# A gated-linear-attention layer on one core: attention-v turned to channel-major, half-tile sums in rows, the one-hot by fp32r products

## The chip, the core and the metric

The kernel runs on one core of a Trainium2 chip. The metric is the device time of one execution in microseconds (us). The core's engines work beside each other and wait for each other by semaphores: TensorE (PE; its weight loads are PEld), VectorE (DVE), ScalarE (ACT), GpSimd (POOL), and SyncE (SP), which only issues DMAs here.

## What is computed

Eight sequences of 1024 rows and 512 channels pass two blocks, each added to its input. In short form:

```python
x = x + xattn(layernorm(x), ctx)       # W_in product + a decayed running sum over ctx rows
x = x + ffn(layernorm(x))

def ffn(x):                            # H = 8 heads, DK = DV = 64, 4 experts, chunks of 64 rows
    q1, k1, v = x @ Wq * scale, x @ Wk, x @ Wv
    q2, k2 = x @ Wqa @ Wqb * scale, softmax(x @ Wka @ Wkb)
    gk1, gk2 = log_sigmoid(x @ Wg1a @ Wg1b + bg1) / 16, log_sigmoid(x @ Wg2a @ Wg2b + bg2) / 16
    e = softmax(x @ We); mask = one_hot(argmax(e)); rw = e * mask
    o = chunk_gla(q1, k1, v, gk1) + sum_over_experts(chunk_gla(q2 * rw, k2 * rw, v, gk2 * mask))
    g = x @ Wga @ Wgb
    o = o * rsqrt(mean(o * o) + EPS) * norm_w * silu(g)
    return o @ Wo

def chunk_gla(q, k, v, gk):            # per chunk of 64 rows, with a state S per head
    g = cumsum(gk); qg, kg = q * exp(g), k * exp(-g)
    o = tril(qg @ kg.T) @ v + qg @ S
    S = S * exp(g_last) + (k * exp(g_last - g)).T @ v
```

## The kernel before, in words

The 8192 rows are cut into 64 tiles of 128 rows, and a tile holds two chunks ("half-tiles", j = 0 and 1). The order of work is written out by hand: each engine has a function `step(i, u)` that lists its instructions, and each waits by `at(engine, semaphore, tile)` for what it reads or overwrites. A step works on three tiles at once: a = i is in the first block, b = i - 1 gets its projections and gates, c = i - 2 gets attention, norm and the output product. The steps are run by a loop that holds two of them.

PE's step, in order: the low-rank products of b (`low`), the turn of xs of a, the scores of c (`attention`), the turn of `low_tok`, the query product (with the one-hot's transpose in the middle, L816), the gate products (`gates`), the square of the one-hot (L824, bf16), the key product, `up`. Then, for c: `own` (L746, attention weights times v), `dense` (L753, queries times state), `routed` in two halves (L761, four experts, into pair_r and pair_a). Then the cumulative gate products of b (L850 to L856), the value product of b (wv, L725 to L727), the product with `w_depool` (L874), the expert states' updates (L881), the product with w_in, the half-tile sums of the gates (L892, L895), the dense state's update (L902), six turns (L719), the scores of k2 (L740), and the output product (L937 to L941).

- Products of float32 operands run as two passes (x16 in the trace for 8 matmuls); the projections use pairs of fp32r parts (`_hi`, `_lo`).
- PSUM is four pairs of banks: pair_z is banks 0 and 1, pair_o banks 4 and 2, pair_a banks 5 and 6, pair_r banks 7 and 3. `rows(j)` is the half of the partitions that belongs to j.
- `own` and `dense` leave their result row-major in pair_o: `att1` (or `q1_t`) is the stationary operand with 128 columns, `v` (or `state`) the moving one with 64, and j selects the bank.
- `half_r` holds two columns (one for each half-tile), `z2_half` eight (half-tile times expert). For the sums, each 128 channels of the gates are a stationary operand and these few columns the moving one; hi and lo parts, four channel groups and two gates make 16 products. ACT takes the exponential of the result into `dec` (L639, L642).
- DVE adds the routed parts of o by eight operations (L1212, L1214) and then adds pair_o as a ninth (L1221). PE's wv product waits for the first four (`summed(pe, c, NE)`), since it overwrites pair_r, and the product with w_depool for all nine (`summed(pe, c)`).
- DVE computes, for b: `sig` (L1148, the negated gate g), `gate_l` (L1150), then masks and factors, `g_silu` (L1182), `gate_l` again (L1185, after ACT's exponential and logarithm L585 and L587), the maximum and difference of k2 (L1191, L1194), and for a `w_depool` (L1200, a product of two SBUF tiles; the tile's name in the trace is decay_w).
- ACT computes the sigmoid of g by three steps (L579 to L583) ahead of gate_l's two; `sig` is the tile `q2`.
- POOL computes the parts `gate_lo` (L458), `kt1` (L466), the state's decays (L436, L488) and copies x1 to x1_late (L450).

Of the kernel before, what the change touches and what calls it, by code (L numbers as in the profile page):

```python
# [17 lines left out]
ALU = mybir.AluOpType  # L18
ACT = mybir.ActivationFunctionType
# [12 lines left out]
NE = 4  # L32
# [14 lines left out]
def xattn_ffn(nc, x, ctx_in, lens, w_in, b_in, g_res, g_init, wq, wk, wv, wqa, wqb, wka, wkb,  # L47
# [14 lines left out]
    with stack:  # L62
# [3 lines left out]
        def sem(name):  # L66
# [7 lines left out]
        ident = sb("ident", [P, P])  # L74
# [70 lines left out]
        onehot = sb("onehot", [P, NE])  # L145
# [4 lines left out]
        onehot_t = sb("onehot_t", [NE, P], BF16)  # L150
# [3 lines left out]
        half_r = sb("half_r", [P, 2], F32R)  # L154
        z2_half = sb("z2_half", [P, 2, NE], F32R)
# [7 lines left out]
        sig = q2  # L163
# [7 lines left out]
        resid = e1m  # L171
        e2p = sb("e2p", [P, D])
# [4 lines left out]
        kt2 = sb("kt2", [P, D])  # L177
        q1_t = sb("q1_t", [P, PAIRS, P])
# [13 lines left out]

        ones, mean_of, mean_of_q = mask2[:, 0, :], mask2[:, 1, :], dist[:, :]
# [34 lines left out]
            consts_made consts_selected weights_in weights_rounded lens_in small_in lens_float lens_turned lens_summed  # L228
            prologue_step means_made centred g_scaled counts_ready w_in_turned hot_ready hot_used totals_ready tables_ready
# [9 lines left out]
            gt1_made gt2_made dec_made gt1_exped gt2_exped dec_exped dec_kept  # L239
            qt1_made qt2_made k2d_made kt1_made kt2_made  # L240
            q1_turned k1_turned q2_turned k2_turned up_hi_made q1_t_made k1_t_made q2_t_made k2_t_made 
            a1_made a2_made a1_masked a2_masked state_first o_base_made o_half_made o_made o_sum o_sq_made kv0_made kv1_made kvd_made kv0_added kv1_added
# [110 lines left out]
        def _(pool):  # L353
# [9 lines left out]
            g.memset(ident[:, :], 0.0)  # L363
# [26 lines left out]
            then(g.affine_select(out=ident[:, :], in_=ident[:, :], compare_op=ALU.not_equal, fill=1.0, base=0,  # L390
# [31 lines left out]
            def step(i, u):  # L422
                a, b, c = i, i - 1, i - 2
                pa, pb, pc = u, 1 - u, u
                if live(a):
# [5 lines left out]
                    g.tensor_tensor(rs_a[:, :], var_a[:, :], minus_half[:, 0:2], ALU.pow).then_inc(s["a_rs"], 1)  # L431
                if live(c):
# [906 lines left out]
```

## Time and profile before

| | |
|---|---|
| Median of 3 runs (lowest to highest) | 2415.89 us (2415.39 to 2416.46) |
| The profiled execution: time, span | 2414.96 us, 2413.2 us |
| PE busy | 2309.7 us, 96% of the span |
| DVE, ACT, POOL busy | 83%, 53%, 50% |
| Granted clock of PE, mean over the span | 0.989 |

The span is the time from the first to the last instruction in the trace. Matmuls are pipelined, and their modelled durations overlap, so a busy share near 100% says that PE always has work, not that no time is lost. The time from the start of one piece of work to the start of the next is what that piece costs. The chain of work shows it directly: each piece there is followed back to what released it.

### The profile page before, as it was taken

Reading aid. Unit: us, or ns where it says so; the run is one execution under the profiler, and the core shown is the slowest. Engines: PE = TensorE matmul, PEld = TensorE weight load, DVE = VectorE, ACT = ScalarE, POOL = GpSimd, SP = SyncE. Lnnn points to the kernel's source line nnn. Section 1 sums busy time; section 2 is a strip of 40 time slices with the busy share of each in tenths; the row PEclk is TensorE's granted clock in tenths of the full one; section 3 lists DMA queues with packets and bytes.
Section 4 is the critical chain, followed back from the end, with each engine's and each line's share of the span. In section 5 each row is a group of like instructions: output and inputs, shape, how many; then the busy total and the mean of one; then the engine's idle time right before and its main releaser. Section 6 shows DMA issues by size and latency. Waiting matters only on the chain.

```text
span 2413.2 us, 49186 instructions
## 1 busy us (share of the span) xinstructions
PE 2309.7 (96%) x16303; PEld 1799.7 (75%) x16303; DVE 1994.5 (83%) x4397; ACT 1276.8 (53%) x2519; POOL 1215.8 (50%) x940
## 2 busy tenths in 40 slices
PE   3499999999999999999999999999999999999998
PEld 2377787777777777777777778777777777777776
DVE  6678888888888888888888888888888888888885
ACT  2255555555555555555555555555555555555553
POOL 3245545544555555545555554554455555555553
PEclk9799999999999999999999999999999999999998
DMA  4233233233233223223323323323323322322320
GB/s 128 31 40 28 40 43 31 35 43 43 24 42 43 24 41 43 25 40 43 26 39 43 26 39 43 30 35 43 42 24 42 43 24 41 43 25 40 43 13 14
DMA packets 45041, 91.10 MB, mean 38 GB/s; under 512 B 9108, under 2 KB 9204, under 8 KB 45016
## 3 DMA queue, kind: packets, MB, share of 16 engines
q1 hardware_dynamic: 39968, 89.20, 29.5%
q10 hardware_dynamic: 5048, 1.59, 0.3%
q8 instruction: 13, 0.21, 0.0%
q14 instruction: 12, 0.10, 0.0%
HBM read 57.22 MB, written 16.78 MB: 31 GB/s over the span
## 4 chain that ended last, share of the span: by engine, by line
PE 53%; DVE 25%; ACT 10%; issue 10%; DVEq 1%; POOL 0%; SPq 0%; DMA 0%; ACTq 0%; POOLq 0%
PE pair_r L725 6%; PE pair_r L727 5%; PE pair_r L726 5%; PE pair_a L881 5%; DVE o L1214 4%; DVE att L1132 3%; PE pair_o L937 3%; PE pair_a L740 3%; ACT gate_l L587 3%; PE pair_o L938 2%; ACT gate_l L585 2%; PE pair_o L941 2%; PE pair_o L895 2%; PE pair_o L874 2%; PE pair_r L719 2%
## 5 line engine op out<-in xcount | busy, mean ns | idle before, releaser
L458 POOL TENSOR_TENSOR gate_lo<-gate_l,gate_hi 128x512 fp32r<-128x512 f32 x128 | 163.9, 1302 | 261.3 <-ACT gate_hi L604 261.3
L431 POOL TENSOR_TENSOR rs_a<-var_a,minus_half 128x2 f32<-128x2 f32 x64 | 45.2, 706 | 407.1 <-DVE var_a L1113 407.1
L632 ACT ACTIVATE v_e<-pair_r,onehot_rs 128x512 f32<-128x512 f32 x256 | 155.2, 690 | 31.0 <-PE pair_a L881 31.0
L484 POOL TENSOR_TENSOR rs<-var,minus_half 128x1 f32<-128x1 f32 x64 | 37.3, 583 | 248.3 <-DVE var L1292 248.3
L555 ACT CAST xhat_hi<-pair_o 128x512 fp32r<-128x512 f32 x64 | 37.5, 586 | 232.8 <-PE pair_o L719 232.8
L488 POOL TENSOR_TENSOR state<-state,dec 128x1280 f32<-128x1280 f32 x64 | 149.4, 2334 | 2.8 <-DVE state L1274 2.8
L436 POOL TENSOR_TENSOR state<-state,dec_first 128x1280 f32<-128x1280 f32 x64 | 149.6, 2337 | 0.3
L474 POOL TENSOR_TENSOR o<-o,g_silu 128x512 f32<-128x512 f32 x64 | 81.5, 1273 | 125.4 <-ACT q L624 125.4
L746 PEld LDWEIGHTS pair_o<-v,att 128*128 128x128 f32 x1024 | 121.3, 191 | 25.4 <-issue 23.8
L624 ACT ACTIVATE q<-o 128x512 f32<-128x512 f32 x64 | 40.4, 631 | 184.8 <-DVE e1p L1230 169.4
L476 POOL TENSOR_TENSOR o_rs<-o_var,minus_half 128x8 f32<-128x8 f32 x64 | 128.8, 2012 | 6.8
L746 PE MATMUL pair_o<-v,att 128*128 128x64 f32 x1024 | 130.2, 279 | 1.5 <-DVE att L1132 1.4
L881 PE MATMUL pair_a<-v_e,kt 128*64 128x256 f32 x1024 | 126.1, 389 | 3.5 <-DVE o L1221 3.5
L466 POOL TENSOR_TENSOR kt<-k,e1m 128x512 f32<-128x512 f32 x64 | 83.7, 1307 | 90.1 <-ACT e1m L614 90.1
L881 PEld LDWEIGHTS pair_a<-v_e,kt 128*64 128x64 f32 x1024 | 68.5, 138 | 79.8 <-issue 48.5
L725 PE MATMUL pair_r<-wv_hi,xn_hi 128*128 128x512 f32 x256 | 108.7, 425 | 20.0 <-DVE o L1214 20.0
L725 PE MATMUL pair_r<-wq_hi,xn_hi 128*128 128x512 f32 x256 | 111.4, 435 | 0.0
L576 ACT ACTIVATE q<-pair_r,rs 128x512 f32<-128x512 f32 x64 | 44.1, 688 | 126.5 <-PE pair_r L727 126.5
L725 PE MATMUL pair_r<-w_in_hi,xhat_hi 128*128 128x512 f32 x256 | 108.9, 425 | 0.0
L937 PE MATMUL pair_o<-wo_hi,xhat_hi 128*128 128x512 f32 x256 | 108.2, 423 | 0.7 <-ACT xhat_hi L658 0.7
L725 PE MATMUL pair_r<-wk_hi,xn_hi 128*128 128x512 f32 x256 | 107.5, 420 | 0.0
L1313 DVE TENSOR_TENSOR x_late<-pair_o,x_late 128x512 f32<-128x512 f32 x64 | 44.3, 692 | 71.1 <-PE pair_o L941 71.1
(396 smaller groups left out, 8124.4 us busy)
## 6 DMA issues: line engine op xcount, KB each, us to landing
ctx<-in_ctx SPq DMA_DIRECT2D x64, 512.0 KB, 3.6
xs<-in_x SPq DMA_DIRECT2D x64, 256.0 KB, 3.7
depool_last<-depool SPq DMA_DIRECT2D x64, 256.0 KB, 11.1
out<-x_late SPq DMA_DIRECT2D x64, 256.0 KB, 2.0
ctx<-in_L_xattn_W_in SPq DMA_DIRECT2D x1, 1024.0 KB, 6.3
q<-in_L_ffn_Wq SPq DMA_DIRECT2D x2, 256.0 KB, 7.7
state<-in_L_ffn_Wo SPq DMA_DIRECT2D x4, 128.0 KB, 8.7
b_in_s<-in_L_xattn_b_in ACTq DMA_DIRECT2D x1, 256.0 KB
```

Source lines behind the costliest of these rows:

```text
L436: g.tensor_tensor(state[:, :, :, :], state[:, :, :, :], dec_first[:, pc, :, :].unsqueeze(3).to_broadcast([P, PAIRS, SLOTS, DK]), ALU.mult) ...
L458: g.tensor_tensor(gate_lo[:, z, :], gate_l[:, z, :], gate_hi[:, z, :].bitcast(F32), ALU.subtract).then_inc(s[lo], 1)
L476: g.tensor_tensor(o_rs[:, :], o_var[:, :], minus_half[:, :], ALU.pow).then_inc(s["o_rs_made"], 1)
L488: g.tensor_tensor(state[:, :, :, :], state[:, :, :, :], dec[:, pc, 1, :, :].unsqueeze(3).to_broadcast([P, PAIRS, SLOTS, DK]), ALU.mult).th ...
L632: last = sc.mul(v_e[:, e, :], bank[3][:, :], onehot_rs[:, e:e + 1])
L725: mm(dst, x_hi[:, k, :], w_hi[:, k, :], start=(k == 0), stop=False)
L726: mm(dst, x_hi[:, k, :], w_lo[:, k, :], start=False, stop=False)
L727: return mm(dst, x_lo[:, k, :], w_hi[:, k, :], start=False, stop=(k == KC - 1))
L746: mm(pair_o[:, j, pr * DK:(pr + 1) * DK], att1[:, j, pr, :], v[:, pc, head_cols(pr, j)], start=(pr == 0), stop=False, skip_group_check=True)
L881: last = mm(bank[bk][rows(j), which * NE * DK:(which + 1) * NE * DK], kt2[:, hd], v_e[:, :, hd], start=True, stop=True)
L937: mm(bank[2][:, :], o_t_hi[:, k, :], wo_hi[:, k, :], start=(k == 0), stop=False)
L1214: last = ve.scalar_tensor_tensor(part, one, onehot_late[:, pc, e:e + 1], part, ALU.mult, ALU.add)
```

## The change

Four things change together.

- `own` and `dense` exchange their operands: v (or the state) is the stationary operand with 64 columns, att1 (or q1_t) the moving one with 128. The result is channel-major and lies in bank 4 alone, half-tile j on its 64 partitions. ACT copies it to SBUF (`o_base_t`, in e1p's space), PE turns it back by four transposes into bank 4, and DVE's ninth sum reads it from there. The waits for res_made and silu_made inside `own` go; `state_first` is now awaited ahead of it.
- The half-tile sums exchange their operands too: `half_r` and `z2_half` are padded to 2 x 5 columns and are the stationary operand, the gates move with 512 columns. Four products leave 10 rows in bank 2. ACT takes their exponential (`dec_rows`, in k1's space), PE turns them by four transposes, ACT copies the result to `dec`.
- The one-hot is kept as fp32r. It is turned by a product with an fp32r identity instead of a transpose, and the turned one is squared in fp32r instead of bf16.
- The order around this moves. DVE makes gate_l's negation before g's, `g_silu` after e1p's product, `w_depool` after the eight sums. ACT does the sigmoid's steps later, around the exponentials of the cumulative gates; `sig` uses x1's space, so DVE waits for x1_moved, and POOL copies x1 to x1_late before the state's decay. ACT's exponential `decay_w` moves behind that of k2.

On PE, the place between `up` and the wv product (before, then after; names are output tile <- operands):

```order
L769 MATMUL pair_a<-w_up_hi,up_lo 128x512 x2
L746 MATMUL pair_o<-v,att 128x64 x8
L753 MATMUL pair_o<-state,q_t 128x64 x8
L761 MATMUL pair_r<-state,q_t 128x4x64 x4
L761 MATMUL pair_a<-state,q_t 128x4x64 x4
L850 MATMUL pair_z<-gate_hi,cum_mat 128x512
```

```order
L774 MATMUL pair_a<-w_up_hi,up_lo 128x512 x2
L751 MATMUL pair_o<-att,v 64x128 x8
L758 MATMUL pair_o<-q_t,state 64x128 x8
L766 MATMUL pair_r<-state,q_t 128x4x64 x4
L766 MATMUL pair_a<-state,q_t 128x4x64 x4
L722 MATMUL pair_o<-ident_r,e1p 128x128 x4
L852 MATMUL pair_z<-gate_hi,cum_mat 128x512
```

Own and dense keep their places with outputs of 64 x 128, and a turn of e1p (o_base_t) stands ahead of the cumulative products.

On PE, the place of the half-tile sums, from the last four of the sixteen products before, and from all four of them after:

```order
L892 MATMUL pair_o<-half_r,gate_hi 128x2
L892 MATMUL pair_o<-half_r,gate_lo 128x2
L895 MATMUL pair_o<-z_half,gate_hi 128x8
L895 MATMUL pair_o<-z_half,gate_lo 128x8
L902 MATMUL pair_o<-v,kt 64x64 x8
L719 MATMUL pair_a<-ident,e2p 128x128 x4
L719 MATMUL pair_z<-ident,kt 128x128 x4
L719 MATMUL pair_r<-ident,e1p 128x128 x4
L719 MATMUL pair_o<-ident,kt 128x128 x4
L719 MATMUL pair_r<-ident,q 128x128 x4
```

```order
L895 MATMUL pair_o<-gate_hi,half_r 10x512
L896 MATMUL pair_o<-gate_lo,half_r 10x512
L895 MATMUL pair_o<-gate_hi,z_half 10x512
L896 MATMUL pair_o<-gate_lo,z_half 10x512
L902 MATMUL pair_o<-v,kt 64x64 x8
L722 MATMUL pair_a<-ident_r,e2p 128x128 x4
L722 MATMUL pair_z<-ident_r,kt 128x128 x4
L722 MATMUL pair_r<-ident_r,e1p 128x128 x4
L722 MATMUL pair_o<-ident_r,kt 128x128 x4
L921 MATMUL pair_o<-ident_r,k 128x10 x4
L722 MATMUL pair_r<-ident_r,q 128x128 x4
```

The four products write 10 rows, and their turn (L921; k holds dec_rows) stands behind that of kt1.

On DVE, the place from fac_q to the ninth sum, with what each waits for:

```order
L1178 TENSOR_SCALAR fac_q<-fac 128x1 [waits q2_copied,fac_made]
L1182 TENSOR_TENSOR g_silu<-pair_o,q 128x512 [waits o_gated_made,sig_made]
L1185 SCALAR_TENSOR_TENSOR gate_l<-gate_l,pair_z 128x1024 [waits z_ln]
L1191 TENSOR_REDUCE k_max<-pair_a 128x8 [waits k2_summed,k2d_made,k2_made]
L1194 TENSOR_TENSOR k_exp<-pair_a,k_max 128x512 [waits a2_made,k2_maxed]
L1200 TENSOR_TENSOR decay_w<-decay_w,in_past 128x128 [waits dep_made,decay_made,past_made]
L1212 TENSOR_SCALAR o<-pair_r,onehot_late 128x2x128 [waits o_half_made,o_n_made]
L1214 SCALAR_TENSOR_TENSOR o<-pair_r,onehot_late,o 128x2x128 [waits o_sum] x3
L1212 TENSOR_SCALAR o<-pair_a,onehot_late 128x2x128 [waits o_made,o_n_made]
L1214 SCALAR_TENSOR_TENSOR o<-pair_a,onehot_late,o 128x2x128 [waits o_sum] x3
L1221 TENSOR_TENSOR o<-o,pair_o 128x512 [waits o_sum,o_base_made]
```

```order
L1187 TENSOR_SCALAR fac_q<-fac 128x1 [waits q2_copied,fac_made]
L1190 SCALAR_TENSOR_TENSOR gate_l<-gate_l,pair_z 128x1024 [waits z_ln]
L1196 TENSOR_REDUCE k_max<-pair_a 128x8 [waits k2_summed,k2d_made,k2_made]
L1199 TENSOR_TENSOR k_exp<-pair_a,k_max 128x512 [waits a2_made,k2_maxed]
L1211 TENSOR_SCALAR o<-pair_r,onehot_late 128x2x128 [waits o_half_made,o_n_made]
L1213 SCALAR_TENSOR_TENSOR o<-pair_r,onehot_late,o 128x2x128 [waits o_sum] x3
L1211 TENSOR_SCALAR o<-pair_a,onehot_late 128x2x128 [waits o_made,o_n_made]
L1213 SCALAR_TENSOR_TENSOR o<-pair_a,onehot_late,o 128x2x128 [waits o_sum] x3
L1220 TENSOR_TENSOR decay_w<-decay_w,in_past 128x128 [waits dep_made,decay_made,past_made]
L1225 TENSOR_TENSOR o<-o,pair_o 128x512 [waits o_sum,o_base_turned]
```

g_silu has left this place, w_depool's product (decay_w) stands behind the eight sums, and the ninth waits for the turn instead of for `dense`.

The core of the diff:

```diff
-                def own(pr, j):
-
-                    mm(pair_o[:, j, pr * DK:(pr + 1) * DK], att1[:, j, pr, :], v[:, pc, head_cols(pr, j)],
-                       start=(pr == 0), stop=False, skip_group_check=True)
...
-                            last = mm(pair_o[:, j, pr * DK:(pr + 1) * DK], q1_t[rows(j), pr, :], state[rows(j), pr, 0, :],
+                            mm(bank[4][rows(j), pr * P:(pr + 1) * P], v[:, pc, head_cols(pr, j)], att1[:, j, pr, :],
+                               start=(pr == 0), stop=False, skip_group_check=True)
...
+                            last = mm(bank[4][rows(j), pr * P:(pr + 1) * P], state[rows(j), pr, 0, :], q1_t[rows(j), pr, :],
                                       start=False, stop=True, skip_group_check=True)
...
-                            te.transpose(bank[0][0:NE, 0:P], onehot[:, :], ident[:, :]).then_inc(s["hot_turned"], 1)
+                            mm(bank[0][0:NE, 0:P], onehot[:, :], ident_r[:, :], start=True, stop=True).then_inc(s["hot_turned"], 1)
...
-                    for pr in range(PAIRS):
-                        own(pr, 0)
-                    at(pe, s["res_made"], c - 1)
-                    at(pe, s["silu_made"], c + 1)
-                    for pr in range(PAIRS):
-                        own(pr, 1)
                     at(pe, s["state_first"], c)
+                    own()
                     dense().then_inc(s["o_base_made"], 1)
...
                     routed(1, pair_a).then_inc(s["o_made"], 1)
+                    at(pe, s["o_base_t_made"], c)
+                    turn(4, o_base_t).then_inc(s["o_base_turned"], 1)
...
-                    for k in range(KC):
-                        for gate, first in ((gate_hi, True), (gate_lo, False)):
-                            mm(bank[2][:, 2 * k:2 * k + 2], gate[:, 0, k * P:(k + 1) * P], half_r[:, :],
-                               start=first, stop=not first)
-                        for gate, first in ((gate_hi, True), (gate_lo, False)):
-                            last = mm(bank[2][:, 8 + 8 * k:16 + 8 * k], gate[:, 1, k * P:(k + 1) * P],
-                                      z2_half[:, :, :].rearrange("p j e -> p (j e)"), start=first, stop=not first)
+                    at(pe, s["silu_made"], b)
+                    for z, sums in ((0, half_r), (1, z2_half)):
+                        sums = sums[:, :, :].rearrange("p j s -> p (j s)")
+                        mm(bank[2][0:2 * SLOTS, :], sums, gate_hi[:, z, :], start=(z == 0), stop=False)
+                        last = mm(bank[2][0:2 * SLOTS, :], sums, gate_lo[:, z, :], start=False, stop=(z == 1))
...
+                    at(pe, s["dec_rowed"], b)
                     turn(4, kt1[:, pb]).then_inc(s["k1_turned"], 1)
+                    for k in range(KC):
+                        last = te.transpose(bank[2][:, 2 * SLOTS * k:2 * SLOTS * (k + 1)], dec_rows[:, k * P:(k + 1) * P],
+                                            ident[0:2 * SLOTS, 0:2 * SLOTS])
+                    last.then_inc(s["dec_turned"], 1)
```

On ACT the sigmoid's steps and the new copies:

```diff
-                    at(act, s["g_neg"], b)
-                    sc.activation(sig[:, :], sig[:, :], ACT.Exp).then_inc(s["g_exp"], 1)
...
+                if live(c):
+                    at(act, s["o_base_made"], c)
+                    at(act, s["q1_turned"], c)
+                    sc.copy(o_base_t[:, :], bank[4][:, :]).then_inc(s["o_base_t_made"], 1)
...
+                    at(act, s["kt1_made"], b)
+                    sc.activation(dec_rows, bank[2][0:2 * SLOTS, :], ACT.Exp).then_inc(s["dec_rowed"], 1)
...
+                    at(act, s["dec_turned"], b)
+                    at(act, s["state_made"], b - 2)
+                    at(act, s["dec_kept"], b - 2)
+                    sc.copy(dec[:, pb, :, :, :], bank[2][:, 0:2 * PAIRS * SLOTS].rearrange("p (a j s) -> p j a s", a=PAIRS, j=2))\
+                        .then_inc(s["dec_exped"], 1)
```

## Rows read from the trace of the kernel before

**Rows 1.** The page's first part: busy us, share, instructions of each engine.

```profile
PE 2309.7 (96%) x16303; PEld 1799.7 (75%) x16303; DVE 1994.5 (83%) x4397; ACT 1276.8 (53%) x2519; POOL 1215.8 (50%) x940
```

**Rows 2.** Stretch: length, busy of PE, PEld, DVE, ACT, POOL, clock, DMA, GB/s.

```profile
1000.00:2000.00 1000.00, 989.93 (x7043) 774.99 (x7042) 842.69 (x1872) 551.58 (x1091) 518.19 (x391) 1.00 0.30 36
```

**Rows 3.** The chain of work, one tile's pieces: start us, us, piece.

```profile
1200.36 0.44 PE pair_z L719 x4
...
1202.55 1.09 PE pair_a L740 x16
...
1204.07 0.23 PE pair_o L938
...
1206.71 0.12 PE pair_z L726
...
1228.56 1.88 PE pair_a L881 x16
...
1235.08 0.61 PE pair_o L902 x16
```

**Rows 4.** PE's timeline: start us, us, line, operation, tiles, stationary, moving, count.

```profile
1218.03 2.00 PE L746 MATMUL pair_o<-v,att 128*128 128x64 f32 x16
1219.96 1.11 PE L753 MATMUL pair_o<-state,q_t 64*128 64x64 f32 x16
1220.90 1.09 PE L761 MATMUL pair_r<-state,q_t 64*128 64x256 f32 x8
1221.94 1.14 PE L761 MATMUL pair_a<-state,q_t 64*128 64x256 f32 x8
1223.00 0.51 PE L850 MATMUL pair_z<-gate_hi,cum_mat 128*128 128x512 f32 x1
...
1223.81 0.51 PE L856 MATMUL pair_z<-gate_lo,cum_mat 128*128 128x512 f32 x1
1224.63 0.50 PE L725 MATMUL pair_r<-wv_hi,xn_hi 128*128 128x512 f32 x1 [0.32 <-DVE o L1214]
...
1227.54 1.02 PE L874 MATMUL pair_o<-ctx,decay_w 128*128 128x512 f32 x2
...
1233.24 0.17 PE L892 MATMUL pair_o<-half_r,gate_hi 128*128 128x2 f32 x1
...
1235.01 0.69 PE L902 MATMUL pair_o<-v,kt 128*64 128x64 f32 x16
```

**Rows 5.** Who waited for whom: us in total, times, longest.

```profile
PE pair_r L725 <- DVE o L1214: 20.0, 63, 0.3
```

**Rows 6.** DVE's timeline in the same tile.

```profile
1214.49 0.68 DVE L1148 TENSOR_SCALAR q<-pair_o 128x512 f32<-128x512 f32 x1
...
1218.03 0.15 DVE L1178 TENSOR_SCALAR fac_q<-fac 128x1 f32<-128x1 f32 x1
...
1219.25 1.22 DVE L1185 SCALAR_TENSOR_TENSOR gate_l<-gate_l,pair_z 128x1024 f32<-128x1024 f32 x1 [0.45 <-ACT gate_l L587]
...
1221.71 0.91 DVE L1200 TENSOR_TENSOR decay_w<-decay_w,in_past 128x128 f32<-128x128 f32 x1
1222.55 0.47 DVE L1212 TENSOR_SCALAR o<-pair_r,onehot_late 128x256 f32<-128x256 f32 x1
...
1226.57 0.69 DVE L1221 TENSOR_TENSOR o<-o,pair_o 128x512 f32<-128x512 f32 x1
```

**Rows 7.** POOL's timeline in the same tile.

```profile
1211.83 2.34 POOL L436 TENSOR_TENSOR state<-state,dec_first 128x1280 f32<-128x1280 f32 x1
...
1221.20 2.56 POOL L458 TENSOR_TENSOR gate_lo<-gate_l,gate_hi 128x512 fp32r<-128x512 f32 x2 [3.96 <-ACT gate_hi L604]
1225.17 1.30 POOL L466 TENSOR_TENSOR kt<-k,e1m 128x512 f32<-128x512 f32 x1 [1.42 <-ACT e1m L614]
```

**Rows 8.** ACT's timeline in the same tile.

```profile
1218.16 1.06 ACT L587 ACTIVATE gate_l<-gate_l 128x1024 f32<-128x1024 f32 x1
...
1221.03 0.61 ACT L605 CAST gate_hi<-gate_l 128x512 fp32r<-128x512 f32 x1
```

More of the change, by code:

```diff
@@ L171, in xattn_ffn @@
         resid = e1m
+        o_base_t = e1p
         e2p = sb("e2p", [P, D])
@@ L388, in then @@
                 pool.wait_ge(s["consts_selected"], done)
[L390 removed]
+            then(g.affine_select(out=ident_0, in_=ident_0, compare_op=ALU.not_equal, fill=1.0, base=0,
                             pattern=[[-1, P]], channel_multiplier=1))
@@ L591, in step @@
                     sc.mul(k1[:, :], bank[3][:, :], rs2[:, pb:pb + 1]).then_inc(s["k1_copied"], 1)
+                    at(act, s["k2_made"], b)
+                    at(act, s["facq_made"], b)
+                    at(act, s["qt2_made"], b - 1)
+                    sc.mul(q2[:, :], bank[6][:, :], fac_q[:, 0:1]).then_inc(s["q2_copied"], 1)
+                    at(act, s["l_made"], b)
+                    at(act, s["dec_made"], b - 1)
+                    sc.copy(gate_hi[:, 0, :], gate_l[:, 0, :]).then_inc(s["l_hi1_made"], 1)
+                    sc.copy(gate_hi[:, 1, :], gate_l[:, 1, :]).then_inc(s["l_hi2_made"], 1)
+                if live(c):
+                    at(act, s["o_base_made"], c)
+                    at(act, s["q1_turned"], c)
+                    sc.copy(o_base_t[:, :], bank[4][:, :]).then_inc(s["o_base_t_made"], 1)
+                if live(b):
+                    at(act, s["k2_subbed"], b)
+                    sc.activation(k2_exp[:, :], k2_exp[:, :], ACT.Exp).then_inc(s["k2_exped"], 1)
                 if live(a):
@@ L596, in step @@
                 if live(b):
-                    at(act, s["k2_made"], b)
-                    at(act, s["facq_made"], b)
-                    at(act, s["qt2_made"], b - 1)
-                    at(act, s["silu_made"], b)
-                    sc.mul(q2[:, :], bank[6][:, :], fac_q[:, 0:1]).then_inc(s["q2_copied"], 1)
-                    at(act, s["l_made"], b)
-                    at(act, s["dec_made"], b - 1)
-                    sc.copy(gate_hi[:, 0, :], gate_l[:, 0, :]).then_inc(s["l_hi1_made"], 1)
-                    sc.copy(gate_hi[:, 1, :], gate_l[:, 1, :]).then_inc(s["l_hi2_made"], 1)
-                    at(act, s["k2_subbed"], b)
-                    sc.activation(k2_exp[:, :], k2_exp[:, :], ACT.Exp).then_inc(s["k2_exped"], 1)
+                    at(act, s["g_neg"], b)
+                    sc.activation(sig[:, :], sig[:, :], ACT.Exp).then_inc(s["g_exp"], 1)
+                    at(act, s["g_exp"], b)
+                    sc.activation(sig[:, :], sig[:, :], ACT.Ln, bias=1.0).then_inc(s["g_ln"], 1)
                     at(act, s["gt1_made"], b)
                     at(act, s["q1_turned"], b - 1)
+                    at(act, s["o_base_turned"], b - 1)
                     at(act, s["kt1_made"], b - 1)
@@ L687, in _ @@
                 last.then_inc(s["hot_used"], 1)
-            pe.wait_ge(s["counts_ready"], 1)
-            mm(bank[4][:, 0:NT], ones, bound[:, 0:NT], start=True, stop=True).then_inc(s["totals_ready"], 1)
+            pe.wait_ge(s["count_input_made"], B + 1)
+            mm(bank[4][:, 0:NT], ones, bound[:, 0:NT], start=True, stop=True).then_inc(s["sums_made"], 1)
             pe.wait_ge(s["weights_in"], 16 * WEIGHTS)
@@ L1230, in step @@
                     ve.tensor_tensor(e1p[:, :], q1[:, :], e1p[:, :], ALU.mult).then_inc(s["qt1_made"], 1)
+                    at(dve, s["sig_made"], b)
+                    at(dve, s["o_gated_made"], b - 2)
+                    ve.tensor_tensor(g_silu[:, pb, :], bank[2][:, :], sig[:, :], ALU.mult).then_inc(s["silu_made"], 1)
                 if live(c):
```

104 lines of the change are left out of this document (49 added, 55 removed).

## The prediction

> **What bounds the kernel now.** I read the page's head first, then the busy time by stretch, then one tile in the middle of the run on each engine, then the chain. TensorE (PE) is busy 2309.7 of 2413.2 us, 96%; no other engine is above 83% [rows 1]. Between 1000 and 2000 us it is busy 989.9 of 1000 at a granted clock of 1.00 (2.4 GHz) [rows 2], and neither end has room for more than a few us. So one tile costs what PE needs for it, and a price on PE is taken from start to start of neighbouring pieces, not from the modelled durations, which overlap. What busy time hides is a stall: L856 starts at 1223.81, a 512-column product takes 0.23 on the chain [rows 3], so wv's L725 could start at 1224.04; it starts at 1224.63 [rows 4]. That is 0.59 us; the waits give the releaser, DVE's L1214, 63 times [rows 5]. A term of 0.1 us a tile is 6.4 us over 64 tiles.
>
> **Why PE stalls there.** Before wv may overwrite pair_r, DVE must have finished the four sums of the first half of o. They start with L1212, at 1222.55, although routed(0) has ended on PE by 1221.94 (the next piece starts) [rows 4, 6]. In between stands L1200, a 128x128 product that takes 0.91 us, from 1221.71 to 1222.62 [rows 6]. POOL's two gate_lo products run at that time, the first from 1221.20 for half of 2.56 us, so to 1222.48 [rows 7]: DVE's product of two SBUF tiles ends 0.14 after it. I read this as DVE being kept out while POOL works. L1200 itself is late because DVE reached it late: L1185 began at 1219.25 only when ACT's L587 had ended at 1219.22 [rows 6, 8].
>
> **The change on PE, per tile.**
> Own and dense together take from 1218.03 to 1220.90: 1.93 + 0.94 = 2.87 us [rows 4]. Own's operands are swapped: 16 passes with 64 weight columns and 128 moving ones, two output halves side by side. The rows have that form with 64 moving columns (L902, 16 passes in 0.61) and 256 (L881, 1.88) [rows 3]; in a straight line 128 gives 0.61 + 1.27/3 = 1.03. Bounds: 0.61, and 1.88, twice the pace, if the halves did not overlap. Dense becomes 16 passes of 64 rows by 64 weight columns, 128 moving. The nearest row is L740 (64 rows, 128 weight columns, 128 moving, two row halves at once): 1.09 [rows 3], against 0.94 now. Bounds 0.94 and, halves one after the other, 2 x 1.09 = 2.18. There is one more change of array layout: L850 to L856 takes 0.81 for three products that cost 0.23 each, so a change costs 0.12 [rows 3, 4]. The turn of o_base_t adds four transposes, 0.44 [rows 3]. Sum 1.03 + 1.09 + 0.12 + 0.44 = 2.68, a gain of **0.19**.
> The half-tile sums now take from 1233.24 to 1235.01, 1.77 us: 16 products of 2 or 8 moving columns, each with its own 128-column weights [rows 4]. They become four products of 512 columns, 4 x 0.23, a layout change of 0.12, and four transposes, at most 0.44 and at least 4 x 0.04 by L902's pace [rows 3]: 1.48 at most, a gain of **0.29** (to 0.57).
> The one-hot: its product and its square become fp32r with 128 moving columns. The trace has fp32r at 260 columns (0.12 [rows 3]), not at 128. As one pass each they cost about what they did: 0. If narrow fp32r went like full fp32, a pass would cost 2 x 1.09/16 = 0.14 and a product two: 0.27, so at worst 0.3 for both over one pass each. I take 0.1 **more**, nearer to the 260-column row.
>
> **The stall at wv** goes by two moves. z_neg precedes g_neg on DVE, and the three sigmoid steps leave ACT's way, so gate_l's logarithm ends about 2.1 us (two of L587's form) after z_neg: z_neg starts at L1148's 1214.49, takes 1.22 like L1185 of its shape, and z_ln comes near 1217.9, before DVE's fac_q ends (L1178, 1218.03 + 0.15). L1185 then starts near 1218.15 instead of 1219.25, g_silu having left that place, and k_exp, done 2.46 us from there (L1185 at 1219.25, the next, L1200, at 1221.71), ends near 1220.6 [rows 6, 8]. L1200 moves behind the sums. On PE routed(0) now starts at 1218.03 + 1.03 + 0.12 + 1.09 = 1220.27 and ends 1.04 later, 1221.31 [rows 4]; so the sums wait for PE, not for DVE. Four take half of 4.02 (L1212 to L1221 is eight) and end at 1223.4. PE reaches wv after routed(1) (1.06), the turn (0.44) and the cumulative products (1.04) at 1223.85 [rows 3, 4]. The **0.59** is gone, with 0.4 to spare.
> The turn waits for ACT's copy of o_base. ACT does it after gate_hi, whose end comes with L1185's, so 1.14 before L605's 1221.64, near 1220.5; copy 0.6, 1221.1; PE asks at 1222.37. Hidden by 1.2 us. If the z chain were not earlier at all, the copy would end at 1222.25 and still be in time.
>
> **What is late next.** The product of w_depool (L874) waits for all nine sums of o. PE reaches it 2.91 us after wv (1227.54 - 1224.63 [rows 4]), at 1226.76. DVE: eight sums from 1221.37 to 1225.39, then L1200 at its new place, then the ninth sum, 0.69 [rows 6]. Free of POOL (0.91 less 0.77 of waiting, 0.14) L1200 would let the ninth sum end at 1226.2, in time. But POOL's kt product runs 1.30 us from 1225.17 now [rows 7] and, with the cumulative products 0.19 earlier, from 1225.0 then, to 1226.3; kept out till then, L1200 ends at 1226.4 and the ninth sum at 1227.1. PE waits 0.35, or nothing. I put **0.25**, nearer to the first, since L1200's row is of that kind; the range is 0 to 0.6. What else moves is covered. x1_late's copy stands ahead of POOL's state product, which now ends at 1211.83 + 2.34 = 1214.17 [rows 7]; made late by as much as a 1.30 us product it ends at 1215.5, and own asks at 1218.03. The out DMA that POOL now awaits ahead of both may be 2.5 us late before that slack is gone. DVE's new wait for that copy, at g_neg, comes near 1215.7, the copy by 1213.2; were it late, all of DVE's queue would stand behind it. g_silu comes after e1p, about 1229; the half-tile sums ask for it near 1232.5. ACT's exponential of the 10 rows (0.6, by L605's 512 columns) has PE's L902 and three turns ahead of its own turn, 0.61 + 3 x 0.44 = 1.9 [rows 3]. The prologue's four added DVE copies run once, beside PE's means of the weights; uncovered they would cost some 0.6 us in all, by L1178's 0.15.
>
> **Sum.** 0.19 + 0.59 + 0.29 - 0.10 - 0.25 = 0.72 us a tile, times 64: 46. The profiled execution took 2414.96 us (its span of 2413.2 and 1.8 around it), 0.93 under the median of 2415.89. 2415.89 - 46 = **2370**.
>
> **Rivals.**
> *Dense runs its halves one after the other.* In the kernel before, every pair of row halves writes two banks (pair_o, pair_a and pair_r are indexed by j); now both halves of dense write bank 4, on different partitions. No row shows that form. For overlap: L902's column halves write one bank, and take 0.61 for 16 passes. Against: both of them use all 128 rows, so that row tells nothing of row halves. Price: 2.18 instead of 1.09, or 1.88 by L881's pace; 0.79 to 1.09 a tile. It decides from 0.72 on. Time 2370 + 51 to 2370 + 70: 2421 to 2440, **slower**.
> The Trainium skill's page "TensorEngine Tiling (Array Packing)", section "Restrictions and Gotchas", says that different row tiles can't work on the same PSUM bank at the same time; by that rule dense would be serial and this rival would hold. No run here shows it yet, and L902 shows that two halves of a bank can be written together, so I give the rule the smaller chance.
> *DVE's stretch before L874 becomes the bound.* L1200 pays its 0.91 or more and the sums start late: 0.6 instead of 0.25, so 0.37 is left, 24 us: 2392. For: the slack there now is only 1227.54 - (1226.57 + 0.69) = 0.28 [rows 4, 6], and the change shortens PE ahead of it by 0.78. Against: L1200's delay is bounded by one POOL product.
> *Own's halves don't overlap at 128 columns*: 1.88 for 1.03, 0.85 a tile, 54 us: 2424. L881 and L902 both speak against it.
>
> **How the numbers follow.** Forecast as summed, 2338 to 2382: 0.60. DVE bound, 2382 to 2405: 0.18. Dense serial: 0.13. Own serial: 0.05. Rest 0.04 (half faster, half within). About 0.2% (5 us) is what a measurement of this kernel can tell from no change. The low end takes the lower bounds: no wait at L874 (16 us), transposes at 0.16 (18 us): 2336; the high end leaves out the two serial cases. Range 2338 to 2405. Faster 0.60 + 0.18 + 0.02 = 0.80. The serial cases, 0.18, reach 2421 at their cheap end, so 0.05 of them goes to within 0.2%, with half the rest: 0.07. Slower 0.13.
>
> **What would show it.** Own near 1.0 and dense near 1.1 from start to start, at most 0.1 between L856's successor and wv, DVE's first half sum within 0.1 of routed(0)'s end, and a wait of PE on the ninth sum ahead of w_depool's product. Wrong: dense at 1.8 or more; a wait of PE on ACT's o_base copy or on the 10-row exponential; a gain outside these places.

## The result, and the profile after

The changed kernel takes **2357.24 us** (median of 4 runs, 2356.27 to 2357.64), the kernel before 2415.64 (2415.34 to 2416.46) beside it: ratio 0.9757, 95% interval 0.974 to 0.9774. That is 58.4 us, or 0.91 us for each of the 64 tiles, where 46 us and 0.72 were forecast; 2357 lies inside the range and below the forecast of 2370.

The page of the kernel after: the busy time of each engine, as in [rows 1], and further down the shares of the chain of work by engine. The chain runs back from the last instruction, at each step to what released it.

```profile
PE 2259.6 (96%) x16047; PEld 1673.8 (71%) x16047; DVE 1978.8 (84%) x4400; ACT 1326.5 (56%) x2519; POOL 1213.9 (52%) x940
...
PE 81%; DVE 13%; issue 4%; POOL 0%; DVEq 0%; ACT 0%; SPq 0%; DMA 0%; ACTq 0%; POOLq 0%
```

In the kernel before, the same line of the page reads:

```profile
PE 53%; DVE 25%; ACT 10%; issue 10%; DVEq 1%; POOL 0%; SPq 0%; DMA 0%; ACTq 0%; POOLq 0%
```

So the chain of work before lay on TensorE for half of the time only, and for a third on VectorE and ScalarE, although TensorE was busy 96%; now it lies on TensorE for 81%. TensorE is busy 50 us less, about as much as the time fell. ScalarE has 50 us more (the copy of o_base among it), and by the waits TensorE waits for it only twice, 2.0 us in the whole run. The stretch of [rows 2], same columns:

```profile
1000.00:2000.00 1000.00, 993.93 (x7105) 739.61 (x7102) 856.32 (x1922) 586.96 (x1118) 531.45 (x401) 1.00 0.31 38
```

The clock is granted in full as before, and TensorE's busy share is a little higher. One tile on TensorE, against [rows 4] (start, us, line, operation, stationary by moving size, count):

```profile
1224.54 1.09 PE L751 MATMUL pair_o<-att,v 128*64 128x128 f32 x16
1225.56 1.09 PE L758 MATMUL pair_o<-q_t,state 64*64 64x128 f32 x16
1226.58 1.13 PE L766 MATMUL pair_r<-state,q_t 64*128 64x256 f32 x8
1227.55 1.03 PE L766 MATMUL pair_a<-state,q_t 64*128 64x256 f32 x8
1228.51 0.66 PE L722 MATMUL pair_o<-ident_r,e1p 128*128 128x128 f32 x4
1228.92 0.48 PE L852 MATMUL pair_z<-gate_hi,cum_mat 128*128 128x512 f32 x1
...
1229.70 0.40 PE L858 MATMUL pair_z<-gate_lo,cum_mat 128*128 128x512 f32 x1
1229.93 0.51 PE L728 MATMUL pair_r<-wv_hi,xn_hi 128*128 128x512 f32 x1
...
1232.61 0.39 PE L730 MATMUL pair_r<-wv_hi,xn_lo 128*128 128x512 f32 x1
1233.16 1.13 PE L876 MATMUL pair_o<-ctx,decay_w 128*128 128x512 f32 x2 [0.16 <-DVE o L1225]
1234.22 1.95 PE L883 MATMUL pair_a<-v_e,kt 128*64 128x256 f32 x16
...
1238.96 0.40 PE L895 MATMUL pair_o<-gate_hi,half_r 128*10 128x512 f32 x1
...
1239.98 0.69 PE L902 MATMUL pair_o<-v,kt 128*64 128x64 f32 x16
...
1242.49 0.41 PE L921 MATMUL pair_o<-ident_r,k 10*128 10x10 f32 x4
1242.84 0.66 PE L722 MATMUL pair_r<-ident_r,q 128*128 128x128 f32 x4
1243.33 0.60 PE L722 MATMUL pair_z<-ident_r,x 128*128 128x128 f32 x4
1243.86 1.16 PE L743 MATMUL pair_a<-q_t,k_exp 64*128 64x128 f32 x16
```

From start to start: own (L751) 1.02, dense (L758) 1.02, routed (L766) 1.93, the turn of o_base 0.41, the cumulative products to wv 1.01: 5.39 us. In [rows 4] the way from own to the time at which wv could have started was 6.01, and 0.59 of stall came on top. Now wv follows its predecessor by 0.23, so the stall is gone. The new wait stands ahead of w_depool's product (L876). In the tile of [rows 4] in the kernel before, the same place was:

```profile
1227.30 0.40 PE L727 MATMUL pair_r<-wv_hi,xn_lo 128*128 128x512 f32 x1
1227.54 1.02 PE L874 MATMUL pair_o<-ctx,decay_w 128*128 128x512 f32 x2
1228.49 1.95 PE L881 MATMUL pair_a<-v_e,kt 128*64 128x256 f32 x16
```

L876 starts 0.55 behind the last wv product, where before it was 0.24, and takes 1.06 instead of 0.95. It is longer because its weights come late too: their load (PEld) waits for the same sum and starts at 1233.16, with the product, where before it started at 1227.31, 0.23 ahead of it. The waits of the kernel after give the releaser:

```profile
PE pair_o L876 <- DVE o L1225: 11.3, 62, 0.4
```

It is there in 62 tiles. VectorE in the same tile, against [rows 6]:

```profile
1226.33 0.69 DVE L1199 TENSOR_TENSOR k_exp<-pair_a,k_max 128x512 f32<-128x512 f32 x1
1227.83 0.48 DVE L1211 TENSOR_SCALAR o<-pair_r,onehot_late 128x256 f32<-128x256 f32 x1 [0.82 <-PE pair_r L766]
...
1230.31 1.52 DVE L1213 SCALAR_TENSOR_TENSOR o<-pair_a,onehot_late,o 128x256 f32<-128x256 f32 x3
1231.75 0.76 DVE L1220 TENSOR_TENSOR decay_w<-decay_w,in_past 128x128 f32<-128x128 f32 x1
1232.43 0.67 DVE L1225 TENSOR_TENSOR o<-o,pair_o 128x512 f32<-128x512 f32 x1
```

and POOL, against [rows 7]:

```profile
1231.06 1.30 POOL L467 TENSOR_TENSOR kt<-k,e1m 128x512 f32<-128x512 f32 x1 [2.12 <-ACT e1m L618]
```

VectorE now waits for TensorE ahead of the sums, not the other way round. Its small product L1220 takes 0.76 us and ends at 1232.51, 0.15 behind POOL's product (1231.06 + 1.30 = 1232.36); the ninth sum L1225 ends 0.6 later, and TensorE waits for it.

### The profile page after: what moved, and what is told of

It is laid out like the page before. It is cut to its first block, busy times and chain, and to the rows that moved or that the text cites. A ratio compares the mean times of both kernels' runs of the same rounds, so it can differ in the third digit from the quotient of the medians.

```text
span 2355.1 us, 48772 instructions
## 1 busy us (share of the span) xinstructions
PE 2259.6 (96%) x16047; PEld 1673.8 (71%) x16047; DVE 1978.8 (84%) x4400; ACT 1326.5 (56%) x2519; POOL 1213.9 (52%) x940
## 4 chain that ended last, share of the span: by engine, by line
PE 81%; DVE 13%; issue 4%; POOL 0%; DVEq 0%; ACT 0%; SPq 0%; DMA 0%; ACTq 0%; POOLq 0%
PE pair_r L728 9%; PE pair_r L730 8%; PE pair_r L729 8%; PE pair_a L743 6%; DVE o L1213 6%; PE pair_a L883 5%; PE pair_o L942 3%; PE pair_o L876 3%; PE pair_r L766 3%; PE pair_r L722 3%; PE pair_o L751 3%; PE pair_o L758 3%; DVE o L1211 3%; PE pair_o L943 3%; PE pair_o L946 3%
## 5 line engine op out<-in xcount | busy, mean ns | idle before, releaser
L580 ACT ACTIVATE gate_l<-gate_l 128x1024 f32<-128x1024 f32 x64 | 68.0, 1063 | 118.2 <-DVE gate_l L1157 118.2
L943 PE MATMUL pair_o<-wo_lo,xhat_hi 128*128 128x512 f32 x256 | 101.8, 398 | 0.0
```

Source lines behind the costliest of these rows:

```text
L943: mm(bank[2][:, :], o_t_hi[:, k, :], wo_lo[:, k, :], start=False, stop=False)
```

## The experiments

Theory: the gain comes from several places on TensorE, and needs the new order on VectorE and ScalarE; part is given back at L876, because POOL's product keeps VectorE's small one waiting. Rivals: layout or order alone would do; or L1220's time has nothing to do with POOL. (The layout alone is experiment 1. Of the order, one move alone was run, experiment 3; the whole new order with the old layout was not.) "Before" is timed beside every run and lies at 2414.5 to 2416.8. Diffs are against the kernel after unless said otherwise.

**1. The new layout of own and dense alone**, in the kernel before: own's operands swapped, dense channel-major, copy and turn of o_base; no new order, sums and one-hot as before.

```diff
-mm(pair_o[:, j, pr * DK:(pr + 1) * DK], att1[:, j, pr, :], v[:, pc, head_cols(pr, j)],
...
+mm(bank[4][rows(j), pr * P:(pr + 1) * P], v[:, pc, head_cols(pr, j)], att1[:, j, pr, :],
...
```

> The kernel before with the channel-major own and dense alone (ACT's copy of o_base after gate_hi, the turn behind routed, the ninth sum from the turned one); sums, one-hot and order as before. Theory (the value product waits for DVE's sums, and these start only when w_depool's product is done, whatever PE does): what PE saves there (0.62 us by the trace of the changed kernel) is waited for, the time stays that of before: 2415 us. Rival (PE's work counts): 64 x 0.62 = 40 us faster: 2376 us.

Measured: 2412.82 (2411.96 to 2415.51), ratio 0.9995 (0.9986 to 1.0005): worth nothing that can be told from zero. Its waits, and one tile of TensorE, show where the shorter work went:

```profile
PE pair_a L770 <- DVE k_exp L1201: 44.8, 63, 0.8
```

```profile
1183.00 1.09 PE L755 MATMUL pair_o<-att,v 128*64 128x128 f32 x16
...
1186.88 1.13 PE L770 MATMUL pair_a<-state,q_t 64*128 64x256 f32 x8 [0.70 <-DVE k_exp L1201]
...
1189.14 0.40 PE L862 MATMUL pair_z<-gate_lo,cum_mat 128*128 128x512 f32 x1
1189.57 0.50 PE L732 MATMUL pair_r<-wv_hi,xn_hi 128*128 128x512 f32 x1
```

TensorE reaches the second half of routed while VectorE still reads pair_a for k_exp, and waits 0.7 us there in every tile; 0.2 us of the stall ahead of wv is left as well (1189.14 + 0.23 to 1189.57). From own to wv the tile takes 6.57 us, against 6.60 in the kernel before (1218.03 to 1224.63): VectorE sets the pace of this stretch, and the new layout on its own only moves the stall. The theory had the time right, and the place of most of the wait wrong.

The kernel before has a small wait at the same place, which no row of waits names, as TensorE's modelled pieces overlap. VectorE's k_exp there:

```profile
1221.10 0.69 DVE L1194 TENSOR_TENSOR k_exp<-pair_a,k_max 128x512 f32<-128x512 f32 x1
```

It ends at 1221.79, and the weight load of routed's second half starts at 1221.91, 0.12 later. In nearly every tile of the kernel before, and of experiments 1 and 2, that distance is 0.11 to 0.12; in the kernel after it is 0.3, so TensorE no longer waits for k_exp.

**2. The new layout, sums and one-hot with the old order** of VectorE and ScalarE: g_neg ahead of z_neg, the sigmoid steps and g_silu, and w_depool's exponential and product at their old places.

```diff
-ve.tensor_scalar(gate_l[:, :, :], pair_z[:, :, :], -1.0, 87.0, ALU.mult, ALU.min).then_inc(s["z_neg"], 1)
...
+ve.tensor_scalar(gate_l[:, :, :], pair_z[:, :, :], -1.0, 87.0, ALU.mult, ALU.min).then_inc(s["z_neg"], 1)
```

> The changed kernel with the old order on DVE and ACT: g's negation before gate_l's, the sigmoid's three steps ahead of gate_l's on ACT, g_silu before gate_l's second step, w_depool ahead of the eight sums; PE's new forms stay. Theory (up to the value product the tile goes at DVE's pace): PE's shorter own only makes PE wait longer ahead of the value product, and just the half-tile sums' 0.32 us a tile is left, 64 x 0.32 = 20 under the kernel before: 2395 us, with a stall of 0.8 us or more before the value product. Rival (the gain is PE work, the order only shifts waits): 0.59 comes back and the 0.31 ahead of w_depool's product goes, 18 us over the changed kernel: 2375 us.

Measured: 2399.66 (2397.84 to 2402.32), ratio 0.9932 (0.9915 to 0.9948). That is near the theory's 2395; 42 us of the gain hang on the order. The row of routed's second half in this kernel, with its wait:

```profile
1214.22 1.14 PE L767 MATMUL pair_r<-state,q_t 64*128 64x256 f32 x8
1215.98 1.13 PE L767 MATMUL pair_a<-state,q_t 64*128 64x256 f32 x8 [0.62 <-DVE k_exp L1203]
```

The first half takes 1.76 from start to start instead of 0.97: the same wait as in experiment 1. Forecast and theory put the order's worth at the stall ahead of wv; here it comes one piece earlier.

**3. One move of the order alone**, in the kernel before: w_depool's product behind the eight sums.

> The kernel before with one move: DVE's product w_depool stands behind the eight sums instead of ahead of them. Theory (the 0.59 us ahead of the value product came from that product, which waited for POOL): the sums start at 1222.05 instead of 1222.55, the value product 0.5 earlier; behind it the ninth sum now comes 0.3 late; 0.2 a tile is left, 13 us: 2402 us (2395 without the wait behind it). Rival (DVE is simply that far behind, and the product costs its 0.91 wherever it stands): no change, 2415 us.

Measured: 2408.9 (2402.86 to 2410.75), ratio 0.9972 (0.9963 to 0.9982). A small gain, between the two. In the trace the sums start when TensorE releases them, and wv's stall shrinks from 0.59 to 0.19 (1220.69 + 0.23 to 1221.11); w_depool's matmul, in turn, starts 0.14 later behind its predecessor (0.38 for 0.24) and takes 0.11 longer (1.06 for 0.95):

```profile
1220.69 0.45 PE L856 MATMUL pair_z<-gate_lo,cum_mat 128*128 128x512 f32 x1
1221.11 0.50 PE L725 MATMUL pair_r<-wv_hi,xn_hi 128*128 128x512 f32 x1
...
1223.78 0.39 PE L727 MATMUL pair_r<-wv_hi,xn_lo 128*128 128x512 f32 x1
1224.16 1.12 PE L874 MATMUL pair_o<-ctx,decay_w 128*128 128x512 f32 x2
1225.22 1.95 PE L881 MATMUL pair_a<-v_e,kt 128*64 128x256 f32 x16
```

That leaves 0.15 a tile (the neighbouring tile has 0.26 of stall and 0.18 behind it, 0.15 again): 10 us by the rows, which come from the fastest of the ten runs, and 7 by the ratio. VectorE's product takes 0.59 us at its new place:

```profile
1222.92 0.59 DVE L1215 TENSOR_TENSOR decay_w<-decay_w,in_past 128x128 f32<-128x128 f32 x1
```

POOL's product runs there from 1222.06 for 1.30 us, so this one too ends 0.15 behind it (1223.51 and 1223.36).

**4. Dense with its halves apart**: first the four pairs of one row half, then those of the other.

```diff
-for pr in range(PAIRS):
-    for j in range(2):
+for j in range(2):
+    for pr in range(PAIRS):
```

> The changed kernel with the eight products of dense in another order: the four of half-tile 0 first, then the four of half-tile 1, so that neighbours no longer lie on different halves of the array. Theory (two halves that write one bank on different partitions run at once, and that is why 16 passes take 1.02 us): passes go one after the other at about 0.117, dense takes 1.9 us, 0.85 a tile, 54 us slower: 2411 us. Rival (a pass of 128 columns costs 0.064 by itself, or the halves are serial in either order): 2357 us.

Measured: 2388.53 (2387.73 to 2389.17), ratio 0.9889 (0.9872 to 0.9905). The row of dense and its successor:

```profile
1204.86 1.58 PE L758 MATMUL pair_o<-q_t,state 64*64 64x128 f32 x16
1206.37 1.14 PE L766 MATMUL pair_r<-state,q_t 64*128 64x256 f32 x8
```

1.51 from start to start, against 1.02 alternated. 0.49 x 64 = 31 us, as the times say (31.3). So the two halves do run at once although both write bank 4. The single passes show how. Alternated, a pass of each half starts within 0.007 us of the other, and the next pair 0.10 later. Apart, the passes of one half follow each other by 0.109, and only the second half's first four run beside the first half's last four (from 1205.35 on); eight of the sixteen run alone. That is why running them apart costs half of the 0.79 to 1.09 that I had put on it.

**5. The half-tile sums as before** (16 products of 2 or 8 columns, three exponentials).

> The changed kernel with the half-tile sums as before: sixteen products of 2 or 8 columns and three exponentials straight into dec, no turn of the 10 rows. Theory (work on PE behind the product of w_depool, where nothing else is late): 1.77 us instead of 1.02 + 0.43, 0.32 a tile, 20 us slower: 2378 us. Rival (DVE or ACT bounds that stretch, so the sums were covered): 2357 us.

Measured: 2370.09 (2367.86 to 2372.38), ratio 0.9815 (0.9799 to 0.9831): 13 us, 0.20 a tile, between theory and rival. By the rows, the way from the first sum to the second scores (L743) is 5.15 us here and 4.90 in the kernel after.

**6. The one-hot as before** (a transpose, and a bf16 square).

```diff
-mm(bank[0][0:NE, 0:P], onehot[:, :], ident_r[:, :], start=True, stop=True).then_inc(s["hot_turned"], 1)
+te.transpose(bank[0][0:NE, 0:P], onehot[:, :], ident[:, :]).then_inc(s["hot_turned"], 1)
...
-onehot_t = sb("onehot_t", [NE, P], F32R)
+onehot_t = sb("onehot_t", [NE, P], BF16)
```

> The changed kernel with the one-hot as before: a transpose of float32 and a square in bf16. Theory (the fp32r square costs 0.25 us from start to start where the bf16 one took 0.16, the fp32r product costs what the transpose did): 0.09 us a tile, 6 us faster: 2351 us. Rival (PE waits for DVE further on in the tile, so what PE saves there it waits for later): 2357 us.

Measured: 2349.12 (2348.58 to 2349.74), ratio 0.9725 (0.9709 to 0.9741), 8 us **faster** than the kernel after. The fp32r square takes 0.25 us (1220.38 to 1220.63), the bf16 one 0.16:

```profile
1218.06 0.22 PE L829 MATMUL pair_a<-onehot_t 4*128 4x128 bf16 x1
1218.22 0.50 PE L728 MATMUL pair_r<-wk_hi,xn_hi 128*128 128x512 f32 x1
```

The whole gain lies in this stretch: from the second scores (L743) to the next own a tile takes 15.60 us in the kernel after and 15.47 here, in the mean of the tiles, and 0.13 x 64 = 8 us. The square is 0.10 of that, and its weight load (PEld) starts with it in both kernels and takes 0.18 us in fp32r, 0.09 in bf16; the rest is spread over its neighbours.

**7. w_depool's product back ahead of the sums**, with its exponential ahead of the first gate_hi, all else as in the kernel after.

> The changed kernel with one move back: w_depool's product ahead of the eight sums, and ACT's exponential for it ahead of gate_hi so that it is there in time. Theory (DVE idles 0.82 us there until routed(0) is done; the product is kept out until POOL's first gate_lo product ends, 0.13 after routed(0), so the sums start no later than now; the ninth sum then comes 0.68 earlier): PE's wait ahead of the product with w_depool goes, 0.32 to 0.42 us a tile, 20 to 27 us: 2334 us. Rival (this place was what made PE stall ahead of the value product in the kernel before, and does again): 0.5 us there for 0.32 behind it, 12 us slower: 2369 us.

Measured: **2330.3** (2329.66 to 2331.01), ratio 0.9651 (0.9635 to 0.9667), 27 us faster than the kernel after. VectorE and TensorE:

```profile
1214.11 0.90 DVE L1206 TENSOR_TENSOR decay_w<-decay_w,in_past 128x128 f32<-128x128 f32 x1
1215.00 0.48 DVE L1217 TENSOR_SCALAR o<-pair_r,onehot_late 128x256 f32<-128x256 f32 x1
```

```profile
1214.71 1.03 PE L767 MATMUL pair_a<-state,q_t 64*128 64x256 f32 x8
...
1216.86 0.40 PE L859 MATMUL pair_z<-gate_lo,cum_mat 128*128 128x512 f32 x1
1217.10 0.49 PE L729 MATMUL pair_r<-wv_hi,xn_hi 128*128 128x512 f32 x1
...
1220.00 1.02 PE L877 MATMUL pair_o<-ctx,decay_w 128*128 128x512 f32 x2
1220.95 1.95 PE L884 MATMUL pair_a<-v_e,kt 128*64 128x256 f32 x16
```

The product still takes 0.90, but now in a time in which VectorE had been waiting for TensorE; the sums start 0.29 behind routed's first half, as in the kernel after (0.28), and TensorE waits neither at wv nor at w_depool's product.

**8. The same product in another form**, with a scalar in it.

```diff
-ve.tensor_tensor(w_depool[:, :], decay_w[:, :], in_past[:, :], ALU.mult).then_inc(s["dep_w_made"], 1)
+ve.scalar_tensor_tensor(w_depool[:, :], decay_w[:, :], 1.0, in_past[:, :], ALU.mult, ALU.mult).then_inc(s["dep_w_made"], 1)
```

> The changed kernel with w_depool's product as a scalar_tensor_tensor (times 1.0) at its place instead of a tensor_tensor. Theory (any DVE operation with two operands in SBUF is kept out while POOL's product runs): 2357 us, the operation again near 0.76. Rival (the form of the operation decides, not POOL): it takes about 0.2, the ninth sum comes 0.5 earlier, PE's 0.32 us of waiting goes: 2337 us.

Measured: 2355.27 (2354.72 to 2355.96), ratio 0.9756 (0.9739 to 0.9772). Nothing that can be told from the kernel after, and the instruction keeps its length (shortest, middle and longest in ns):

```profile
L1220 DVE SCALAR_TENSOR_TENSOR decay_w<-decay_w,in_past x64: 291/768/1137, 92.5 to 2279.6; 128x128 f32<-128x128 f32 x64
```

That fits the theory without showing POOL's part; experiment 9 does that.

**9. POOL's first k-tilde product behind w_depool's.**

```diff
+if live(a):
+    at(pool, s["dep_w_made"], a)
+if live(b):
 g.tensor_tensor(kt1[:, pb, :], k1[:, :], e1m[:, :], ALU.mult).then_inc(s["kt1_made"], 1)
```

> The kernel after, with one wait more: POOL starts its first k-tilde product (1.30 us) only when DVE's product for w_depool (decay_w by in_past, 128x128) is made. In the kernel after POOL's product started at 1231.06 and w_depool's at 1231.75, and w_depool's took 0.76 us and ended 0.15 behind POOL's. Theory (POOL's running product keeps DVE's product of two SBUF operands waiting): w_depool's takes about 0.2 us, the ninth sum ends some 0.5 us earlier, TensorE's wait of 0.31 us a tile ahead of w_depool's matmul goes, and the time falls by 0.31 x 64 = 20 us to about 2337 (2334 to 2344). Rival (the product costs 0.76 us there by itself, or POOL's later start is paid elsewhere): w_depool's stays near 0.76 and the time near 2357, or above.

Measured: 2328.38 (2327.67 to 2328.91), ratio 0.9636 (0.962 to 0.9652). All instances of the product, shortest, middle and longest in ns, in the kernel after and then in this one:

```profile
L1220 DVE TENSOR_TENSOR decay_w<-decay_w,in_past x64: 291/767/1144, 92.1 to 2279.5; 128x128 f32<-128x128 f32 x64
```

```profile
L1223 DVE TENSOR_TENSOR decay_w<-decay_w,in_past x64: 280/281/1139, 92.3 to 2252.7; 128x128 f32<-128x128 f32 x64
```

767 becomes 281 with nothing changed but POOL's start: POOL's running product did keep it waiting. The gain is 28.9 us, 0.45 a tile, more than the 0.31 that I had put on the wait alone; with the 0.11 by which w_depool's matmul had been longer behind its wait, the rows give 0.42. TensorE's row has its usual distances back (w_depool's matmul 0.23 behind its predecessor, and 0.95 long), and in the page's chain TensorE has 96%, as in experiment 7 with 95%.

**10 to 12. The two best edits with the bf16 one-hot**: experiment 7 with 6, twice, and 9 with 6.

> The kernel after with the two single edits that gained time put together: w_depool's product back ahead of the half-tile sums, with its exponential ahead of the first gate_hi (2330.3 us alone), and the one-hot turned and squared in bf16 as before (8 us less alone). Theory (the two lie in different places of TensorE's row of work, one ahead of the weights wk, one ahead of w_depool's matmul, and TensorE waits for almost nothing between): the gains add, 2330.3 - 8 = about 2322 (2319 to 2326). Rival (with TensorE's wait gone some other engine sets the period, so the shorter one-hot only makes TensorE wait somewhere): 2330, no less.

> The kernel with w_depool's product ahead of the sums and the bf16 one-hot once more, in five rounds: its four runs lay between 2323.9 and 2328.5, and its profiled execution's span was 2322.2, 7.1 below that of the same kernel with the fp32r one-hot. If the gains add: a median near 2323. If not: near 2328.

> The kernel after with POOL's first k-tilde product behind w_depool's (2328.4 us alone) and the one-hot turned and squared in bf16 as before (8 us less alone). If the two gains add, as TensorE's row of work says (the bf16 one-hot is shorter by 0.09 us for the square, and TensorE waits for nothing that repeats): about 2320 (2318 to 2323). If, as the other pairing of such edits came out (2328.0 where 2322 was expected), the shorter one-hot is worth only 2 us once TensorE's wait is gone: 2326.

Measured: 7 with 6: 2327.96 (2323.91 to 2328.47), ratio 0.9634 (0.9618 to 0.965), and again 2325.12 (2322.41 to 2327.1), 0.9616 (0.9603 to 0.9629). 9 with 6: **2323.66** (2322.58 to 2324.64), ratio 0.9612 (0.9599 to 0.9625), the fastest median here and clearly under both kernels. The shorter one-hot is worth 2 to 5 us in these by the medians, and 4 to 8 by the ratios to the kernel before beside each; the intervals are as wide as these differences, so they can't be told from the 8 us of experiment 6. In 7 with 6 the traces show where a part of it may go: wv's first product comes 0.28 behind its predecessor in the mean of the tiles, against 0.24 in 7 alone, 0.04 x 64 = 3 us.

## Why the prediction was right, and where its terms were off

| us a tile | forecast | measured |
|---|---|---|
| own to wv on TensorE, stall left out | +0.19 | +0.62 (6.01 - 5.39), a hidden wait of before in it |
| stall ahead of wv | +0.59 | +0.59 |
| half-tile sums | +0.29 | +0.25 by rows, +0.20 by experiment 5 |
| one-hot | -0.10 | -0.09 by the square's rows, -0.13 by experiment 6 |
| ahead of and in w_depool's product | -0.25 | -0.42 by rows (0.31 + 0.11), -0.42 and -0.45 by experiments 7 and 9 |
| sum | 0.72 | 0.95 by rows of one tile, 0.90 from own to own (35.82 and 34.93, means of the tiles), 0.91 by the times |

What held: the stall ahead of wv went, by the order that was forecast, the sums and the one-hot came out near their prices, and the ninth sum's wait took a part back. What did not hold is the premise that "one tile costs what PE needs for it". From own to wv the kernel before went at VectorE's pace: with TensorE's work there shorter, and the old order, it took as long as before (experiment 1), and the chain of work lay on TensorE for 53% only. So the 0.19 and the 0.59 are not two gains that add. Together they were forecast as 0.78 and came to 1.21 (0.62 + 0.59), and they came because layout and order changed together, where the forecast had priced them apart. That the time came out near the forecast is in part luck: the error in the **0.19** (0.43 too small a gain) was partly offset by the one in the 0.25 below (0.17 too small a loss).

The mis-sized term is the **0.19**. Own (1.02) was as forecast. Dense took 1.02 instead of 1.09; the layout change of 0.12 that I added did not show; routed, which I left at 2.10, took 1.93; the turn and the cumulative products were 0.03 shorter each. That is 0.43 us a tile, 28 us. Routed's part is not work that became less: its second half waited for k_exp in the kernel before and was longer behind that wait (1.06, now 0.96), and I read the start of that half, 1221.94, as the end of the first. With k_exp early the wait is gone. By the prediction's own signs, a gain outside the named places counts against it, and routed's 0.17 is one. Own, dense and routed together (4.97 in [rows 4], 3.97 now) are the safer comparison: another tile of before has routed at 2.01 and own longer by as much, since k_exp set the end of the stretch.

The second term that was off is the wait at w_depool's product, 0.25 for 0.42. The calculation from the rows had given 0.35, and I took less; the price of a matmul that is longer after a wait was not in it. Its cause was the one named: experiment 9 shows it. Free of POOL the small product takes 0.28, not the 0.14 that the forecast had worked out, as that was only its part behind POOL's end.

The stall at wv: the order did what was forecast (VectorE reaches k_exp early and waits for TensorE), but with less to spare. The first half sum starts 0.28 after routed's first half ends, not within 0.1, and the four sums end about where wv asks for the bank. And experiments 1 and 2 show that without the order the shorter own runs into k_exp's reading of pair_a, a wait that the forecast had not named. The two waits that were named as signs of being wrong, on ScalarE's copy of o_base and on the exponential of the 10 rows, are in no row of the waits. (The low end of the range, 2338, is 2 us above the 2336 that its bounds add up to.)

The rivals: dense did not run serially (experiment 4). The Trainium skill's page "TensorEngine Tiling (Array Packing)", section "Restrictions and Gotchas", says that different row tiles can't use one PSUM bank at the same time. This trace disagrees for two halves that write different partitions of the bank, with 1.02 us alternated and 1.51 apart, and the measurement decides. "VectorE's stretch as the bound" happened in part: L1220 paid its wait, but the sums did not start late, and it cost 0.42, not 0.6. Own's halves overlapped.

## What to carry to other kernels

Shortening the work of the busiest engine pays only once the engines that free its buffers are ahead: here the new layout was worth nothing alone and the old order cost 42 us. A busy share of 96% did not tell this; the page's chain, with 53% on TensorE, did. A small product of two SBUF tiles should stand where its engine waits anyway, or where POOL is idle. After a change with several parts, undo each one: the one-hot cost time, and one move and one wait were worth 27 to 29 us more.

## What the runs showed of the hardware

VectorE's 128x128 product of two SBUF tiles takes 0.28 us by itself. When POOL's product is running it ends 0.14 to 0.15 behind that, in nearly every tile, whether this makes it 0.91 us long (the kernel before), 0.77 (after) or 0.59 (the tile of experiment 3). The sums with a PSUM operand are not held: the last three ran beside POOL's start at 1231.06 in their usual 1.52 us. The Trainium skill's page "SBUF — State Buffer", section "SBUF: two separate sides", says that a VectorE instruction with two SBUF inputs and a POOL instruction that reads SBUF exclude one another, for the whole instruction of the one that starts first. The trace agrees for POOL's products of 512 columns. One row does not show it: VectorE's L1247 of the kernel before, with SBUF inputs alone, ran from 1231.30 for 0.74 us while POOL's L476, of 8 columns, ran from 1230.86 for 2.02.

Two row halves that write the same bank on different partitions run at once when they alternate (0.064 us a pass), and where their passes meet when they don't (0.094 in the mean, 0.109 from one pass to the next for a half alone).

A product whose weight load had to wait is longer itself: w_depool's two products take 1.06 us from start to start with the load starting beside them, and 0.95 with the load 0.23 ahead.
